# Expert routing in a perceiver kernel: the inverse token table built on the chip, with one gather and one scatter for each routed block

**Profile.** The page is one execution under the profiler, slowest core; times in us unless marked ns, Lnnn a source line. Parts: engine busy times, 40 slices in busy tenths (PEclk is TensorE's granted clock), DMA queues, the critical chain, the costliest instruction groups (busy, mean ns, idle before and its releaser), DMA issues. The chain is left out here.

```text
span 888.8 us, 38765 instructions
## 1 busy us (share of the span) xinstructions
PE 758.5 (85%) x17710; PEld 635.5 (72%) x17710; DVE 586.2 (66%) x1129; ACT 364.5 (41%) x736; POOL 169.1 (19%) x441
## 2 busy tenths in 40 slices
PE   4697879998989998988998989978969897789991
PEld 2544869998989998988997988977754764334440
DVE  3977557776876876785875875646476786773223
ACT  3876415333535334534333531112157774242230
POOL 3020210311220311321311320202001025140003
PEclk9899989999999999999999999989989568899996
DMA  9989960364392454391464290420474933244515
GB/s 334 386 173 177 264 105 4 57 93 174 40 193 93 61 99 165 52 199 73 63 99 163 39 189 25 102 47 3 144 235 122 305 104 117 71 143 98 134 67 153
DMA packets 177951, 114.77 MB, mean 129 GB/s; under 512 B 146364, under 2 KB 156660, under 8 KB 174588
## 3 DMA queue, kind: packets, MB, share of 16 engines
q1 hardware_dynamic: 167148, 99.94, 46.6%
q10 hardware_dynamic: 8640, 6.56, 2.4%
q0 software_dynamic: 2000, 5.80, 2.2%
HBM read 61.94 MB, written 12.85 MB: 84 GB/s over the span
## 5 line engine op out<-in xcount | busy, mean ns | idle before, releaser
L1063 PE MATMUL banks<-qa,ctxT 128*128 128x64 f16 x3744 | 119.6, 195 | 20.1 <-DVE qa L758 11.0
L1063 PEld LDWEIGHTS banks<-qa,ctxT 128*128 128x128 f16 x3744 | 116.0, 99 | 22.4 <-DVE qa L758 12.1
L1014 PEld LDWEIGHTS banks<-wall,whhT 128*128 128x128 f16 x3456 | 107.4, 98 | 12.3 <-issue 6.7
L1014 PE MATMUL banks<-wall,whhT 128*128 128x64 f16 x3456 | 110.1, 193 | 6.6 <-issue 6.5
L1014 PE MATMUL banks<-qa,wall 128*128 128x64 f16 x3456 | 105.2, 193 | 3.8 <-issue 3.5
L1014 PEld LDWEIGHTS banks<-qa,wall 128*128 128x128 f16 x3456 | 102.7, 98 | 4.5 <-issue 3.8
L1082 PEld LDWEIGHTS banks<-qa,wall 128*128 128x128 f16 (+1 forms) x1872 | 90.2, 101 | 10.3 <-issue 10.3
L1082 PE MATMUL banks<-qa,wall 128*128 128x64 f16 (+1 forms) x1872 | 91.1, 197 | 4.1 <-issue 2.0
L1082 PE MATMUL banks<-wall 128*128 128x64 f16 (+1 forms) x936 | 90.0, 197 | 5.3 <-issue 5.2
L1082 PEld LDWEIGHTS banks<-wall 128*128 128x128 f16 (+1 forms) x936 | 85.6, 101 | 0.0
L93 POOL TENSOR_TENSOR wall<-wall 128x64 f32<-128x64 f32 x24 | 12.5, 522 | 307.3 <-DVE wall L88 307.3
(11 more groups left out here) (289 smaller groups left out, 1482.9 us busy)
## 6 DMA issues: line engine op xcount, KB each, us to landing
wall<-in_ctx_dram SPq DMA_DIRECT2D x17, 1024.0 KB, 10.5
wall<-in_L_ffn_routed_w_dram SPq DMA_DIRECT2D x23, 512.0 KB, 6.7
unit<-in_ctx_dram SPq DMA_DIRECT2D x6, 1024.0 KB, 7.7
xg_scratch<-room SPq DMA_DIRECT2D x1, 3840.0 KB, 18.2
y_scratch<-room ACTq DMA_DIRECT2D x15, 256.0 KB, 2.0
ctxT<-in_L_xattn_gru_wih_dram SPq DMA_DIRECT2D x3, 1024.0 KB, 17.6
ctxT<-in_L_xattn_gru_whh_dram SPq DMA_DIRECT2D x1, 3072.0 KB, 26.3
ctxT<-in_L_attn_Wqkv_dram SPq DMA_DIRECT2D x12, 256.0 KB, 8.3
```

The lines of the kernel that those rows point to most:

```text
L1014: mm = pe.matmul(dst[o], a, b, start=start, stop=True, skip_group_check=True)
L1063: mm = pe.matmul(score[n][:, t * K:(t + 1) * K], a, q, start=(k == 0), stop=(k == 3 * DC - 1), skip_group_check=True)
```

**Timings so far.**

| | before |
|---|---|
| median time of 3 runs | 892.56 us |
| the profiled execution's span, first to last instruction | 888.8 us |
| TensorE matmul busy | 758.5 us (85%) |
| VectorE / ScalarE / GpSimd busy | 586.2 / 364.5 / 169.1 us |
| mean granted TensorE clock | 0.936 |
| first shared block starts at | 760.7 us |
| first routed block starts at | 797.2 us |
| DMA bytes in all | 114.77 MB |

**Computes.**

```
x = x + slot_attention(layernorm(x), ctx_1024, ...)   # 3 iterations, 8 batches, 1601 context rows each
x = x + attention(layernorm(x), ...)                  # 16 heads
x = x + ffn(layernorm(x), ...)

ffn(x):                                  # 512 tokens, 8 routed experts, 2 shared ones
    logits = x @ router_w + router_b
    topk_vals, topk_idx = top_k(logits, 2)
    gates = softmax(logits kept at topk_idx only)
    expert(x) = silu(x @ w1) * (x @ w3) @ w2          # 512 -> 256 -> 512
    return sum_e gates[e] * routed_e(x) + sum_s shared_s(x)
```

**Change tried.**

- The zero fill of the list in DRAM and the list itself are dropped.
- GpSimd makes the rows' low halves (VectorE did). The rows, both halves, are stored to DRAM in token order by 4 plain DMAs.
- VectorE builds selector matrices (which pair sits at which place within a block, and in which block), and 8 small matmuls at step 2 multiply them by token numbers. The product is the inverse table: for each place of each block, its token and its destination.
- For each routed block one indirect DMA gathers 128 rows from DRAM into one of four SBUF buffers, and a transposing DMA turns them from there.
- GpSimd issues one indirect DMA a block that scatters the results into `y_scratch` in token order. The gather for block k + 4 is issued by GpSimd behind the scatter of block k.
- At the end 4 plain DMAs load the results, two for each token.

The diff, cut to its core (declarations of buffers and semaphores are left out):

```diff
-            sp.wait_ge(cleared, 1)
-            each = NB * P // (P - HD)
-            sp.dma_start(e.xg_d.rearrange("(p b) d -> p b d", b=each), nothing[HD:P].unsqueeze(1).to_broadcast([P - HD, each, 2 * D])).then_inc(e.zeroed, 16)
...
-            pool.memset(nothing, 0.0).then_inc(cleared, 1)
...
+        rows_of = in_0[:, 0:4 * D].bitcast(F16).rearrange("p (b d) -> p b d", b=4)
...
-            sp.wait_ge(scattered, 2 * RT * 16)
+            for t in range(RT):
+                sp.wait_ge(x16_lo, t + 1)
+                sp.dma_start(x16_d[t * P:(t + 1) * P, :], x16[:, t].rearrange("p i d -> p (i d)")).then_inc(x16_stored, 16)
...
                 if k >= 4:
                     sp.wait_ge(hid_done, FIRST + k - 3)
-                sp.dma_start_transpose(xg[:, k % 4], e.xg_d[k * P:(k + 1) * P, :]).then_inc(xg_in[k % 4], 16)
+                sp.wait_ge(rows_in[k % 4], 16 * (k // 4 + 1))
+                sp.dma_start_transpose(xg[:, k % 4], rows_of[:, k % 4]).then_inc(xg_in[k % 4], 16)
+            for s in range(RT):
+                sp.wait_ge(y_stored[s], 16 * len(range(s, NB, RT)))
+            for t in range(RT):
+                sp.dma_start(got[:, :, t], y_d[1:1 + 2 * ROWS, :].rearrange("(j t p) d -> t p j d", j=2, t=RT)[t]).then_inc(got_in[t], 16)
             for t in range(RT):
                 sp.wait_ge(summed, t + 1)
                 sp.dma_start(out.rearrange("b k d -> (b k) d")[t * P:(t + 1) * P, :], rows[:, t]).then_inc(o_out, 16)
...
-            pool.wait_ge(e.zeroed, 16)
-            pool.wait_ge(placed, 1)
+            pool.iota(row_i, pattern=[[1, P]], base=-P, channel_multiplier=0).then_inc(numbered, 1)
+            pool.iota(id_i[:, 0], pattern=[[0, 2], [P, RT]], base=0, channel_multiplier=1).then_inc(numbered, 1)
+            pool.iota(id_i[:, 1], pattern=[[ROWS, 2], [P, RT]], base=1, channel_multiplier=1).then_inc(numbered, 1)
+            pool.iota(place_in[:], pattern=[[1, NB]], base=1 + 2 * ROWS, channel_multiplier=NB).then_inc(numbered, 1)
+            pool.iota(start_i, pattern=[[P, NB + 1]], base=0, channel_multiplier=0).then_inc(numbered, 1)
+            pool.wait_ge(numbered, 5)
+            for dst, src in ((row_no, row_i), (ids.rearrange("p i j t -> p (i j t)"), id_i.rearrange("p i j t -> p (i j t)")),
+                             (unused, place_in[:]), (starts, start_i)):
+                pool.tensor_copy(dst, src).then_inc(tables, 1)
             for t in range(RT):
-                pool.wait_ge(x16_lo, t + 1)
-                for j in range(2):
-                    pool.indirect_dma_start(e.xg_d[:, :], bass.IndirectOffsetOnAxis(where_i[:, j, t:t + 1], axis=0),
-                                            x16[:, t].rearrange("p i d -> p (i d)"), None).then_inc(scattered, 16)
-            for s in range(RT):
-                pool.wait_ge(y_stored[s], 16 * len(range(s, NB, RT)))
-            for t in range(RT):
-                for j in range(2):
-                    pool.indirect_dma_start(got[:, j, t], None, y_d[:, :],
-                                            bass.IndirectOffsetOnAxis(where_i[:, j, t:t + 1], axis=0)).then_inc(got_in[t], 16)
+                pool.wait_ge(x16_hi, t + 1)
+                pool.tensor_tensor(x16[:, t, 1].rearrange("p (c r) -> p c r", c=DC), e.xn[:, t],
+                                   x16[:, t, 0].rearrange("p (c r) -> p c r", c=DC), ALU.subtract).then_inc(x16_lo, 1)
+
+            def gather(k):
+                if k == 0:
+                    pool.wait_ge(x16_stored, 16 * RT)
+                    pool.wait_ge(token_out, 1)
+                if k >= 4:
+                    pool.wait_ge(xg_in[k % 4], 16 * (k // 4))
+                pool.indirect_dma_start(rows_of[:, k % 4], None, x16_d[:, :],
+                                        bass.IndirectOffsetOnAxis(token_of[:, k:k + 1], axis=0)).then_inc(rows_in[k % 4], 16)
+
+            for k in range(4):
+                gather(k)
+            pool.wait_ge(goes_out, 1)
+            for k in range(NB):
+                pool.wait_ge(y_copied, k + 1)
+                pool.indirect_dma_start(y_d[:, :], bass.IndirectOffsetOnAxis(goes_to[:, k:k + 1], axis=0),
+                                        ysb[:, k % RT], None).then_inc(y_stored[k % RT], 16)
+                if k + 4 < NB:
+                    gather(k + 4)
...
                     act.wait_ge(y_stored[k % RT], 16 * (k // RT))
                 act.activation(ysb[:, k % RT], yb[:, k % RT], ACT.Copy, scale=1.0 / (WS * GS)).then_inc(y_copied, 1)
-                act.wait_ge(y_copied, k + 1)
-                act.dma_start(y_d[k * P:(k + 1) * P, :], ysb[:, k % RT]).then_inc(y_stored[k % RT], 16)
...
                     st.after(st(dve.tensor_reduce(where[:, j], key, AX, ALU.add)))
-                dve.tensor_copy(where_i[:], where[:]).then_inc(placed, 1)
+                dve.wait_ge(tables, 4)
+                st.after(st(dve.tensor_tensor(behind, where[:].unsqueeze(3).to_broadcast([P, 2, RT, NB + 1]),
+                                              starts.unsqueeze(1).unsqueeze(1).to_broadcast([P, 2, RT, NB + 1]), ALU.is_ge)))
+                st.after(st(dve.tensor_reduce(blocks_behind, behind, AX, ALU.add)))
+                st.after(st(dve.scalar_tensor_tensor(within, blocks_behind, -float(P), where[:], ALU.mult, ALU.add)))
+                for j in range(2):
+                    dve.tensor_tensor(low_is[:, j], within[:, j].unsqueeze(2).to_broadcast([P, RT, P]),
+                                      row_no.unsqueeze(1).to_broadcast([P, RT, P]), ALU.is_equal).then_inc(placed, 1)
+                st.after(st(dve.tensor_tensor(block_is, behind[:, :, :, 0:NB], behind[:, :, :, 1:NB + 1], ALU.subtract)))
+                for i in range(2):
+                    dve.tensor_tensor(id_at[:, i], block_is, ids[:, i].unsqueeze(3).to_broadcast([P, 2, RT, NB]), ALU.mult)                        .then_inc(placed, 1)
                 st.after(st(dve.tensor_tensor(past, right(sums[1], 0).unsqueeze(1).to_broadcast([P, NB, NE]),
                                               block_no[:].unsqueeze(2).to_broadcast([P, NB, NE]), ALU.is_le)))
                 st.after(st(dve.tensor_reduce(owner[:], past, AX, ALU.add)))
                 st.after(st(dve.tensor_scalar(owner[:], owner[:], NE - 1.0, None, ALU.min)))
                 dve.tensor_copy(owner_i[:], owner[:]).then_inc(owned, 1)
 
...
+            def tokens_out():
+
+                dve.wait_ge(tabled, 1)
+                dve.tensor_copy(token_of[:], table[:, 0:NB]).then_inc(token_out, 1)
+
+            def places_out():
+
+                st.after(st(dve.scalar_tensor_tensor(away, table[:, NB:2 * NB], 0.0, unused, ALU.is_equal, ALU.mult)))
+                st.after(st(dve.tensor_tensor(goes, table[:, NB:2 * NB], away, ALU.add)))
+                dve.tensor_copy(goes_to[:], goes).then_inc(goes_out, 1)
 
...
                               ALU.subtract, ALU.mult).then_inc(e.x_ready, 1)
             gated(0)
             tile_low(dve, e, yb[:, LAST], LAST)
-            for t in range(2):
-                rows_low(t)
             choose()
-            for t in range(2, RT):
-                rows_low(t)
             find_places()
             for b in range(NALL + 2):
...
                 if 1 <= b < NALL:
                     gated(b)
+                if b == 1:
+                    tokens_out()
+                if b == 4:
+                    places_out()
                 if 1 <= b <= NALL:
                     turned_low(b - 1)
...
                 wall_low(dve, e, *chunks_in(b))
             for t in range(RT):
-                dve.wait_ge(got_in[t], 32)
+                dve.wait_ge(got_in[t], 16)
...
+                if b == 2:
+                    pe.wait_ge(placed, 4)
+                    for jt in range(2 * RT):
+                        mm = pe.matmul(table.rearrange("p (i k) -> p i k", i=2), low_is[:, jt // RT, jt % RT], id_at[:, :, jt // RT, jt % RT],
+                                       start=(jt == 0), stop=(jt == 2 * RT - 1), skip_group_check=True)
+                    mm.then_inc(tabled, 1)
```

More of the change, by code:

```diff
@@ L1336, in project_qkv @@
         wT, xT = big.wT, big.xT
-        room = e.room[:].bitcast(F16)
-        nothing = room[:, 2 * DC * D:2 * DC * D + 2 * D]
         wo_raw = e.room[:, (DC + 1) * D:(2 * DC + 1) * D].rearrange("p (c d) -> p c d", c=DC)
@@ L1342, in project_qkv @@
         small = sb("p_small", [P, 3, RT])
-        cleared = sem("cleared")
         wo_in, b_turned, b_out, projected, proj_out, moved, dve_done = (sem(n) for n in (
@@ L1878, in experts @@
         LAST = RT - 1
+        table = route[:, 4 * RT * NE:4 * RT * NE + 2 * NB]
         rank = sb("e_rank", [P, NE])
@@ L1886, in experts @@
         where = sb("e_where", [P, 2, RT])
-        where_i = sb("e_where_i", [P, 2, RT], I32)
+        place_in, token_of, goes_to = (sb(name, [P, NB], I32) for name in ("e_place_in", "e_token_of", "e_goes_to"))
+        work = e.room[:, 0:2 * RT * D]
```

(21 more changed lines are left out.)

**Outcome.** Slower: a run takes 5.1% more time than it did.

The changed kernel takes 939.49 us, the median of 4 runs (938.27 to 943.27), against 894.08 us for the kernel before (890.83 to 900.21). The ratio is 1.051, with a 95% interval of 1.0457 to 1.0562: slower by 45 us. The profiled execution after is the slowest of its 4 runs (943.27 us), the one before the fastest of its own (890.83 us), so the two spans, 941.5 and 888.8 us, lie 52.7 us apart, some 7 more than the medians.

The account below looks back on a forecast made before the run. TensorE alone was taken to set the routed stage's time, now with waits on a DMA chain. 892.6 + 30.6 (waits) + 2 (later start) - 5.5 (shorter end) = 919.7 us, plus 2 for the clock: 922 us, range 909 to 940.

Parts of the forecast that it names:

- The direction and the way: Whole kernel: slower, chance 0.92, as TensorE loses its lead and waits for gathers issued only after down(k).
- a clock that falls at each wait: Routed stage: case in which TensorE's clock drops at every wait; the kernel then takes 940 us.
- That the routed stage had been TensorE alone and would now wait for DMAs, at every second block, six times: Routed stage: TensorE, busy 69.84 of 70 us, would wait at blocks 4, 6, 8, 10, 12, 14.
- That the chain takes 9.2 us, and each wait 5.1 us, 30.6 us in all: Routed stage: copy 0.6, scatter issue 1.3, gather 3.6, transposing DMA 3.4, hand-overs 0.3 us, against 4.1 us of TensorE work.
- That the clock costs 2 us: Routed stage: waits of 5 in 13 us may lower TensorE's clock in places; 2 us added.
- the DMA traffic: Up products behind waits: rival that DMAs into the memory they read slow them; 939 us or more, no chance given.
- That the first routed block starts 2 us later: Ahead of the routed stage: VectorE builds selectors, some 3 us less what moved low halves return; start 2 us later.
- That the end is 5.5 us shorter: Kernel end: one scatter and four plain loads replace 8 gathers, an estimated 5.5 us shorter.
- That the dropped zero fill gives nothing: Zero fill dropped: it frees queues that nothing waited for, so 0 us.
- that the DMAs of a block can't be had at 4.1 us a block: Routed stage: rival that DMA throughput sets the pace whatever the order; 925 us or more, seven ahead; no chance given.
- that the scatter's transfer delays the gather: Gather queue: rival that the 256 KB scatter delays gather reads, up to 2.7 us more per wait; 916 to 925 us.

**Why the prediction was right in its direction and short in its size.**

The main cause of the 45 us is the order in which GpSimd issues its DMAs: it gathers the rows of block k + 4 behind the scatter of block k's results, which stands behind block k's down product, and that product ends only one step, 4.1 us of TensorE work, before the gathered rows are wanted. With seven gathers issued ahead instead of four and all else left as the change made it, the kernel took 890.5 us, 49 us less than the 939.5 us of the changed kernel and 3 less than the kernel before, timed beside it. The second part of the cause is TensorE's clock, which fell behind the waits: of the 54.7 us by which the routed stage grew in the profiled run, 36.3 are waits and 16.2 slow up products. GpSimd takes its instructions in order, and this trace shows each gather's issue 0.30 us behind the scatter's (884.71 behind 883.42 + 0.99). The Trainium skill, "PSUM — Partial Sum Buffer", section "Engine vs sequencer instructions", states the rule: the queues of ScalarE, VectorE and GpSimd are strictly first in, first out. The trace agrees.

The direction and the way were right. The middle of the forecast, 922 us, was 17.5 us short. The measured 939.5 us lie at the upper end, 940, which the forecast gave for a clock that falls at each wait, and that is what the trace shows.

Step by step:

- **That the routed stage had been TensorE alone and would now wait for DMAs, at every second block, six times.** Right: six waits on the transposing DMA. That they come in pairs follows from the order: the chain turns once for two blocks, and the second block's gather runs in the shadow of the first's. With one more gather ahead, five in all, the kernel took 905.1 us, and its fastest run waited 10.9 us. The picture is not exact everywhere: with the gather issued ahead of the scatter the profiled run had eight shorter waits, the last five at consecutive blocks.
- **That the chain takes 9.2 us, and each wait 5.1 us, 30.6 us in all.** A little short: the waits were 6.05 us on average, 36.3 us, hence a chain of 10.1 us from the down product's end to the next up product. In one turn of it, from 882.52 to 893.23 us: copy and hand-over 0.90 us, scatter's issue and gap 1.29, gather 4.14 with its hand-over, transposing DMA 4.15, hand-over 0.23: 10.7 us. Over the six chains the gather, taken as 3.6 us, was 3.3 to 4.1, on average 3.7; the transposing DMA, taken as 3.4, was 3.1 to 4.2, on average 3.8; the rest is in the hand-overs. Of these terms the scatter's issue was moved out: with the gather issued ahead of it the kernel took 931.4 us, 8 less, close to six times 1.3 us, though with other waits than the six.
- **That the clock costs 2 us.** This is the term that failed, the largest of the miss: the forecast said that waits of 5 in 13 us "may bring that back in places", and priced it at 2 us. In the profiled run it was 16.2 us. TensorE ran at 1.2 GHz behind each of the six waits (two of the six products only in part, with a clock of 0.62 and 0.58 in their windows), and behind the 3.1 us rest ahead of the first routed block; those seven up products took 4.4 to 5.3 us instead of 2.75. The row that the forecast had in hand, a clock of 0.57 between 774 and 780 us, came behind rests of only 1.2 to 1.5 us with small matmuls between them, and the up product in it took 5.18 us. That was reason to price each wait of 5 us at some 2.5 us more. That it is the clock, and not the DMA traffic, was tested by filling the waits with 22 useless matmuls each: four of the six products came back to 2.76 us beside nearly the same DMA share (one that stayed slow 0.31, one at full clock 0.28), and the kernel got 6.9 us faster with more work. In the changed kernel itself the first of the seven ran at a clock of 0.50 while no DMA moved. The clock's cost and the waits' add up here because the up product lies on the same chain as the DMAs that the next pair waits for.
- **That the first routed block starts 2 us later.** 3.5 us, counted from the first shared block. The table's selectors hold VectorE from 774.27 to 777.12 us, and the gating of the second shared block, which stands behind them, starts at 779.15, 0.7 us later than before, counted the same way; TensorE stood 3.0 us for its result. Most of the other 2.8 us comes behind a fallen clock: after that stand it was 0.50 from 780.5 to 783.5 us, a down product took 2.77 us instead of 1.46 and an up product 3.79 instead of 2.75. VectorE, which makes the last weights between the gated results of the shared blocks, waited 3.5 us for these where it had waited 1.2.
- **That the end is 5.5 us shorter.** 5.1 us shorter: one scatter (2.7 us) and four plain loads instead of eight gathers. About right; the 870.7 us from which the forecast counted the gathers stands in the trace (870.68), not in the rows that it cites.
- **That the dropped zero fill gives nothing.** Not settled. From the start of the last matmul group of the recurrence, an earlier stage, to the first shared block the kernel before took 118.5 us and the five profiled kernels without the fill 115.6 to 118.4, with only one profile of the kernel before to set against them. With seven gathers ahead the stretches of the experts add up to 2.1 us more than before (+3.5 in front, +2.9 in the routed stage, -4.3 at the end), and yet its median is 3.1 us lower. The profiled run with seven ahead is the slowest of ten, and the stretch ahead of its first shared block took 765.2 us where it took 760.8 before. Part of the difference in the medians can be the 2.6 us of the first slow product, which was not slow in the profiled run with five gathers ahead (2.76 us behind the same 3.10 us of rest), and part an earlier stage; no run here parts the two.

By the terms as measured in the profiled pair, -0.4 + 3.5 + 54.7 - 5.1 = 52.7 us, all of the difference of the spans. The medians are 45.4 us apart, because the profiled run after was 3.8 us above its median and the one before 3.3 us below its own; fewer slow products may be what makes a run faster, but only one run of each kernel was profiled, so this is not shown.

The rivals: that the DMAs of a block can't be had at 4.1 us a block falls with seven gathers ahead (72.88 of 72.90 us busy in the routed stage, while the transposing DMAs landed in 4.1 and the gathers in 4.2 us); that the scatter's transfer delays the gather falls with the gather issued ahead of the scatter (4.1 us to landing against 3.9).

**What to carry to other kernels.**

When a load made ready in bulk is turned into one per block, write down for each block the last event that its load now stands behind on the queue that issues it, and count the steps from there to its use; the lead in buffers (four here) says nothing if the issue itself is tied to a late event. Here three gathers more in the prologue, with no new buffer, were worth 49 us. A wait of TensorE on a chain that comes back to TensorE can cost its length and slow matmuls behind it, here 6.0 us and 2.3 us on average, so price it at both.

**What the runs showed of the hardware that was not expected.**

- A rest of about the same length sometimes lowers the clock and sometimes not. Ahead of the first routed block 2.94 us of rest were followed by an up product of 2.76 us in the kernel before, 3.10 us by one of 5.30 after the change, and the same 3.10 us by one of 2.76 in the kernel with five gathers ahead. In that one 3.50 us of rest were followed by 4.26 us and 2.94 us by 2.76; with the gather ahead of the scatter, 3.43 us by 2.76; with the added matmuls, even 2.07 us by 4.45. The length of the rest alone does not tell.
- GpSimd's four subtractions of 128x512, moved from VectorE, took 4.50 us, 1.1 us each, where VectorE had taken 1.28 us for two. While they ran, one small VectorE operation with two SBUF inputs took 1.04 us, where its twin a little later took 0.19:

```profile
762.94 4.50 POOL L1980 TENSOR_TENSOR ctxT<-unit,ctxT 128x512 f16<-128x512 f32 x4
...
766.45 1.04 DVE L2073 TENSOR_TENSOR room<-room,e_rank 128x32 f32<-128x32 f32 x1
...
768.64 0.19 DVE L2073 TENSOR_TENSOR room<-room,e_rank 128x32 f32<-128x32 f32 x1
```

The Trainium skill, "GPSIMD Engine Reference", notes in section 1, "Specifications", that GpSimd's SBUF interfaces are shared with VectorE, with contention where a VectorE instruction has two SBUF inputs; the rows agree for this one instruction, and its neighbours of the same kind were not slowed (0.19 us).
